# Cross-attention with two key sets: the packing of queries and keys, and the layout of x, residual and result, in long runs

### Which function is being tuned?

```python
residual = hidden_states
seq = encoder_hidden_states.shape[1]
end_pos = seq - NUM_VIP
enc = encoder_hidden_states[:, :end_pos, :]
vip = encoder_hidden_states[:, end_pos:, :]
q = _heads(lin(hidden_states, Wq), HEADS)
k, v = _heads(lin(enc, Wk), HEADS), _heads(lin(enc, Wv), HEADS)
kv, vv = _heads(lin(vip, Wk_vip), HEADS), _heads(lin(vip, Wv_vip), HEADS)
out = _sdpa(q, k, v).transpose(0, 2, 1, 3).reshape(b, sq, d)
vip_out = _sdpa(q, kv, vv).transpose(0, 2, 1, 3).reshape(b, sq, d)
return lin(out, Wo) + VIP_SCALE * lin(vip_out, Wo_vip) + residual
```

### Which lines change?

Heads lie in q_pack and k_pack in the order of their partition group, five in a row, with the chunks turned by one place so that head 15 keeps the last place. A partition group's five chunks (5 x 256 words) are then one 5 KB run on both sides. The stack's order becomes high, high, low, and the two high copies are one transfer of 72 rows. The host lays x out as 128 rows of 5 KB a unit, and tokens are given to partitions in pairs, so a row of the residual and of the result is one run of 4.6 KB.

```diff
+def slot(c):
+    return (c + 1) % CHUNKS
+def place_of(h):
+    return CHUNKS * (h % PARTS) + slot(h // PARTS) if h < HEADS - 1 else h
...
-        KPACKS = 3 * (PARTS + 1) + 1
-        PACKS = 3 * PARTS
+        KPACKS = 2 * PARTS + 3 + 1
+        PACKS = 2 * PARTS
...
-        r_src = dram["x"].rearrange("b (j t p) e -> b j p t e", t=BLK, p=P)
-        y_dst = out.rearrange("b (j t p) e -> b j p t e", t=BLK, p=P)
+        r_src = dram["x"].rearrange("b (j p t) e -> b j p (t e)", t=BLK, p=P)
+        y_dst = out.rearrange("b (j p t) e -> b j p (t e)", t=BLK, p=P)
...
-                sp.dma_start(x_raw[:, 0:FULL, :], src[0:FULL * P].rearrange("(c p) n -> p c n", p=P)).then_inc(x_in, 16)
-                for half in range(2):
-                    sp.dma_start(x_raw[half * REST:(half + 1) * REST, FULL, :], src[FULL * P:D]).then_inc(x_in, 16)
+                sp.dma_start(x_raw[:].rearrange("p c n -> p (c n)"), src).then_inc(x_in, 16)
...
-            def pack(j, b, part):
+            def pack(j, b, a):
...
-                row, src = ((0, q_hi), (2 * HD, q_hi), (HD, q_lo))[part]
-                for a in range(PARTS):
-                    sp.dma_start(words(q_pack[row:row + HD, b, a:a + PARTS * (CHUNKS - 1) + 1:PARTS, :]),
-                                 words(src[a * HD:(a + 1) * HD, :, :])).then_inc(packed[b], 16)
+                high, low = (words(q[a * HD:(a + 1) * HD]).rearrange("p c n -> p (c n)") for q in (q_hi, q_lo))
+                heads = slice(a * CHUNKS, (a + 1) * CHUNKS)
+                sp.dma_start(words(q_pack[0:LOROW, b, heads, :]).rearrange("p h n -> p (h n)"),
+                             high[:, None, :].to_broadcast([HD, PAIRED, CHUNKS * TOK])).then_inc(packed[b], 16)
+                sp.dma_start(words(q_pack[LOROW:MAXROW, b, heads, :]).rearrange("p h n -> p (h n)"), low).then_inc(packed[b], 16)
...
-            for row, src in ((0, k_hi), (HD, k_hi), (2 * HD, k_lo)):
-                for a in range(PARTS):
-                    sp.dma_start(words(k_pack[row:row + HD, a:a + PARTS * (CHUNKS - 1) + 1:PARTS].rearrange("p h b k -> p h (b k)")),
-                                 words(src[a * HD:(a + 1) * HD, :, :])).then_inc(kpacked, 16)
+            k_both = words(q_pack[:, 1, 0:PAIRED * CHUNKS, :]).rearrange("p (t c) n -> p t c n", t=PAIRED)
+            for a in range(PARTS):
+                rows_in, heads = slice(a * HD, (a + 1) * HD), slice(a * CHUNKS, (a + 1) * CHUNKS)
+                sp.dma_start(words(k_pack[0:LOROW, heads]).rearrange("p h b k -> p (h b k)"),
+                             k_both[rows_in].rearrange("p t c n -> p t (c n)")).then_inc(kpacked, 16)
+                sp.dma_start(words(k_pack[LOROW:MAXROW, heads]).rearrange("p h b k -> p (h b k)"),
+                             k_both[rows_in, 0].rearrange("p c n -> p (c n)")).then_inc(kpacked, 16)
```

More of the change, by code:

```diff
@@ L64, in build @@
     S = dram["x"].shape[1]
+    PAIRED = 2
     HD = D // HEADS
@@ L235, in build @@
         SMALLS = 5
-        KPACKS = 3 * (PARTS + 1) + 1
-        PACKS = 3 * PARTS
+        KPACKS = 2 * PARTS + 3 + 1
+        PACKS = 2 * PARTS
+        LOROW = PAIRED * HD
         MAXES = 2
@@ L281, in load_x @@
             def load_x(j, b):
-                src = x_src[BATCHES * j + b] if isinstance(j, int) else x_src[bass.ds(BATCHES * j + b, 1)].rearrange("o c n -> (o c) n")
-                sp.dma_start(x_raw[:, 0:FULL, :], src[0:FULL * P].rearrange("(c p) n -> p c n", p=P)).then_inc(x_in, 16)
-                for half in range(2):
-                    sp.dma_start(x_raw[half * REST:(half + 1) * REST, FULL, :], src[FULL * P:D]).then_inc(x_in, 16)
+                u = BATCHES * j + b
+                src = x_src[u] if isinstance(j, int) else x_src[bass.ds(u, 1)].rearrange("o p n -> (o p) n")
+                sp.dma_start(x_raw[:].rearrange("p c n -> p (c n)"), src).then_inc(x_in, 16)
             def pack_last(j, b):
@@ L294, in pack_last @@
                 sp.wait_ge(qlo_rdy, CHUNKS * u + SHARED)
-                for row, src in ((0, q_hi), (2 * HD, q_hi), (HD, q_lo)):
+                for row, src in ((0, q_hi), (HD, q_hi), (LOROW, q_lo)):
                     sp.dma_start(words(q_pack[row:row + HD, b, HEADS - 1, :]),
-                                 words(src[PARTS * HD:PARTS * HD + LASTR, 0:SHARED, :])).then_inc(last_packed[b], 16)
-            def pack(j, b, part):
+                                 words(src[PARTS * HD:PARTS * HD + LASTR, 1:CHUNKS, :])).then_inc(last_packed[b], 16)
+            def pack(j, b, a):
                 u = BATCHES * j + b
-                if part == 0:
+                if a == 0:
                     sp.wait_ge(qhi_rdy, CHUNKS * (u + 1))
                     sp.wait_ge(qlo_rdy, CHUNKS * (u + 1))
-                row, src = ((0, q_hi), (2 * HD, q_hi), (HD, q_lo))[part]
-                for a in range(PARTS):
-                    sp.dma_start(words(q_pack[row:row + HD, b, a:a + PARTS * (CHUNKS - 1) + 1:PARTS, :]),
-                                 words(src[a * HD:(a + 1) * HD, :, :])).then_inc(packed[b], 16)
+                high, low = (words(q[a * HD:(a + 1) * HD]).rearrange("p c n -> p (c n)") for q in (q_hi, q_lo))
[3 more added lines that the diff above has]
+                sp.dma_start(words(q_pack[LOROW:MAXROW, b, heads, :]).rearrange("p h n -> p (h n)"), low).then_inc(packed[b], 16)
             def bring_max(j, b):
@@ L350, in load_residual @@
                 reach(sp, y_out, 16 * u)
-                src = r_src[b, j] if isinstance(j, int) else r_src[b, bass.ds(j, 1)].rearrange("o p t e -> (o p) t e")
-                sp.dma_start(resid[:], src).then_inc(res_in, 16)
+                src = r_src[b, j] if isinstance(j, int) else r_src[b, bass.ds(j, 1)].rearrange("o p n -> (o p) n")
+                sp.dma_start(resid[:].rearrange("p t e -> p (t e)"), src).then_inc(res_in, 16)
             def store(j, b):
                 sp.wait_ge(y_rdy, 4 * (BATCHES * j + b + 1))
-                dst = y_dst[b, j] if isinstance(j, int) else y_dst[b, bass.ds(j, 1)].rearrange("o p t e -> (o p) t e")
-                sp.dma_start(dst, resid[:]).then_inc(y_out, 16)
+                dst = y_dst[b, j] if isinstance(j, int) else y_dst[b, bass.ds(j, 1)].rearrange("o p n -> (o p) n")
+                sp.dma_start(dst, resid[:].rearrange("p t e -> p (t e)")).then_inc(y_out, 16)
             def unit(j, b, last):
@@ L414, in _ @@
             sp.wait_ge(klo_rdy, 1)
-            for row, src in ((0, k_hi), (HD, k_hi), (2 * HD, k_lo)):
-                for a in range(PARTS):
-                    sp.dma_start(words(k_pack[row:row + HD, a:a + PARTS * (CHUNKS - 1) + 1:PARTS].rearrange("p h b k -> p h (b k)")),
-                                 words(src[a * HD:(a + 1) * HD, :, :])).then_inc(kpacked, 16)
-                sp.dma_start(words(k_pack[row:row + HD, HEADS - 1].rearrange("p b k -> p (b k)")),
-                             words(src[PARTS * HD:PARTS * HD + LASTR, 0:SHARED, :])).then_inc(kpacked, 16)
+            k_both = words(q_pack[:, 1, 0:PAIRED * CHUNKS, :]).rearrange("p (t c) n -> p t c n", t=PAIRED)
[5 more added lines that the diff above has]
+                             k_both[rows_in, 0].rearrange("p c n -> p (c n)")).then_inc(kpacked, 16)
+            for row, t in ((0, 0), (HD, 1), (LOROW, 0)):
+                sp.dma_start(words(k_pack[row:row + HD, HEADS - 1]).rearrange("p b k -> p (b k)"),
+                             k_both[PARTS * HD:PARTS * HD + LASTR, t, 1:CHUNKS]).then_inc(kpacked, 16)
             sp.wait_ge(marks_rdy, 1)
@@ L440, in _ @@
                     cols = slice(n * HALF, (n + 1) * HALF)
-                    sp.dma_start(y_dst[END[1], END[0], :, t, cols], resid[:, t, cols]).then_inc(y_out, 16)
+                    at = slice(t * D + n * HALF, t * D + (n + 1) * HALF)
+                    sp.dma_start(y_dst[END[1], END[0], :, at], resid[:, t, cols]).then_inc(y_out, 16)
             sp.wait_ge(y_out, 16 * (BATCHES * STEPS + 3))
@@ L490, in guide @@
                 bank = q_bank[GUIDE_AT[first][i]]
-                mm = pe.matmul(bank[:, 0:PARTS * KEYS], q_hi[0:SIZES[c], c, t * P:(t + 1) * P],
-                               k_diag[0:SIZES[c], b, c, :, :], start=True, stop=True)
+                mm = pe.matmul(bank[:, 0:PARTS * KEYS], q_hi[0:SIZES[c], slot(c), t * P:(t + 1) * P],
+                               k_diag[0:SIZES[c], b, slot(c), :, :], start=True, stop=True)
                 if c == CHUNKS - 1:
@@ L516, in scores @@
                 for a in range(2):
-                    mm = pe.matmul(s_bank[k % 2][:, a, :], k_pack[:, 2 * k + a, b, :], q_pack[0:QROWS, b, 2 * k + a, :],
+                    at = place_of(2 * k + a)
+                    mm = pe.matmul(s_bank[k % 2][:, a, :], k_pack[:, at, b, :], q_pack[0:QROWS, b, at, :],
                                    start=True, stop=True)
@@ L879, in split_x @@
                 u = BATCHES * j + b
-                act.wait_ge(x_in, 48 * (u + 1))
+                act.wait_ge(x_in, 16 * (u + 1))
```

(20 more changed lines are left out.)

### Where does the old version spend its time?

The page is one execution under the profiler, slowest core; times in us unless marked ns, Lnnn a source line. Parts: engine busy times, 40 slices in busy tenths (PEclk is TensorE's granted clock), DMA queues, the critical chain, the costliest instruction groups (busy, mean ns, idle before and its releaser), DMA issues.

```text
span 565.6 us, 11046 instructions
## 1 busy us (share of the span) xinstructions
PE 498.2 (88%) x3460; PEld 462.9 (82%) x3460; DVE 348.7 (62%) x739; ACT 294.7 (52%) x585; POOL 293.2 (52%) x253
## 2 busy tenths in 40 slices
PE   7999598799989898989898989898989989795847
PEld 5574576699889897979898989898989979794847
DVE  0454167658567776758685858685867677483451
ACT  0330276738466665647473838383746565363620
POOL 2442346946547473827474647474655656271711
PEclk9999699899989999989998999999898999797678
DMA  8965945345647474755656565746474848365232
GB/s 259 324 178 127 267 103 134 100 109 148 169 112 184 130 180 131 169 144 142 169 128 155 135 157 139 164 138 146 121 179 112 189 121 181 83 135 134 60 79 82
DMA packets 71927, 83.65 MB, mean 148 GB/s; under 512 B 5919, under 2 KB 59683, under 8 KB 71907
## 3 DMA queue, kind: packets, MB, share of 16 engines
q1 hardware_dynamic: 71907, 83.39, 57.6%
HBM read 30.68 MB, written 9.44 MB: 71 GB/s over the span
## 4 chain that ended last, share of the span: by engine, by line
PE 33%; SPq 28%; DMA 17%; issue 7%; DVE 6%; ACT 4%; POOL 3%; ACTq 0%; DVEq 0%; POOLq 0%
SPq L307 15%; PE q_bank L472 14%; DMA q_pack<-q_lo 7%; PE o_bank L583 7%; DMA q_pack<-rows 6%; SPq L296 5%; PE v_bank L529 4%; PE s_bank L517 3%; SPq L331 2%; DVE r_pair L1086 2%; DMA raw_q<-in_wq 2%; PE q_bank L491 2%; ACT p_hi L907 2%; SPq L417 1%; PE o_bank L544 1%
## 5 line engine op out<-in xcount | busy, mean ns | idle before, releaser
L794 POOL TENSOR_TENSOR p_lo<-p_raw,p_hi 128x512 fp32r<-128x512 f32 x128 | 165.0, 1290 | 205.2 <-ACT p_hi L907 205.1
L472 PE MATMUL q_bank<-x_hi,wq_hi 128*117 128x256 f32 (+1 forms) x400 | 120.1, 302 | 1.2 <-POOL wq_lo L816 0.6
L472 PE MATMUL q_bank<-x_hi,wq_lo 128*117 128x256 f32 (+1 forms) x400 | 114.2, 293 | 0.0
L906 ACT ACTIVATE p_raw<-s_bank 128x512 f32<-128x512 f32 x128 | 76.4, 597 | 72.5 <-PE s_bank L517 37.3
L1072 DVE TENSOR_TENSOR o_raw<-v_bank,o_raw 36x512 f32<-36x512 f32 x128 | 86.1, 691 | 37.4 <-ACT o_raw L916 35.3
L1059 DVE TENSOR_REDUCE neg_max<-q_bank 128x3 f32<-128x360 f32 (+1 forms) x160 | 88.4, 553 | 29.8 <-PE q_bank L495 15.3
L583 PE MATMUL o_bank<-wo_hi,ot_hi 128*128 128x288 f32 x310 | 96.3, 311 | 7.9 <-POOL ot_lo L802 4.4
L472 PE MATMUL q_bank<-x_lo,wq_hi 128*117 128x256 f32 (+1 forms) x320 | 94.4, 295 | 0.0
L583 PE MATMUL o_bank<-wo_lo,ot_hi 128*128 128x288 f32 x310 | 91.4, 300 | 0.0
L916 ACT COPY o_raw<-v_bank 46x512 f32<-46x512 f32 x128 | 73.6, 576 | 27.1 <-PE v_bank L529 25.6
L517 PE MATMUL s_bank<-q_pack,k_pack 112*128 112x256 f32 x256 | 53.4, 304 | 36.7 <-issue 20.2
(11 more groups left out here) (110 smaller groups left out, 889.3 us busy)
## 6 DMA issues: line engine op xcount, KB each, us to landing
q_pack<-q_hi SPq DMA_DIRECT2D x96, 180.0 KB
resid<-in_x SPq DMA_DIRECT2D x16, 576.0 KB, 4.0
q_pack<-q_lo SPq DMA_DIRECT2D x48, 180.0 KB
out<-resid SPq DMA_DIRECT2D x15, 576.0 KB, 6.6
x_raw<-in_xt SPq DMA_DIRECT2D x16, 512.0 KB, 5.4
o_all<-o_raw SPq DMA_DIRECT2D x64, 128.0 KB
o_all<-o_raw SPq DMA_DIRECT2D x48, 64.0 KB
x_raw<-in_xt SPq DMA_DIRECT2D x32, 64.0 KB, 3.8
```

The lines of the kernel that those rows point to most:

```text
L472: mm = pe.matmul(bank[0:m, 0:TOK], w[0:k, kk, at:at + m], x[0:k, kk, :], start=(n == 0), stop=(n == len(terms) - 1))
L794: nc.gpsimd.tensor_tensor(p_lo[:, k % RING], p_raw[:, k % RING], p_hi[:, k % RING], ALU.subtract).then_inc(plo_rdy, 1)
L906: nc.scalar.activation(p_raw[:, k % RING], s_bank[k % 2][:], ACT.Exp, scale=SCALE)
```

### How long did it take before?

| what | value |
|---|---|
| time, median of 3 | 571.55 us (569.33 to 575.36) |
| the profiled execution | 567.41 us, span 565.6 us |
| TensorE busy | 498.2 us (88%) |
| VectorE, ScalarE, GpSimd busy | 348.7, 294.7, 293.2 us |
| chain that ended last | PE 33%, SyncE's queue 28%, DMA 17% |
| of it, packing the queries (L307) | 15% |
| DMA packets | 71,927, 83.65 MB; 59,683 of them under 2 KB |
| a residual's load of 576 KB, issue (288.09 us) | 0.39 us |

### What happened to the run time?

Run time went up by 0.59%.

The changed kernel takes 575.51 us (median of 20 runs, 569.30 to 581.59), the kernel before 572.19 us in 20 runs beside it. The ratio is 1.0059, 95% interval 1.0036 to 1.0083: the change made the kernel 0.6% slower. I had forecast 554 us.

A forecast was written before the change was run, and what follows sets the result against it. It took SyncE's queue of packing issues to hold back the scores, with TensorE next; 15 us over 14 units plus 4 us at the start gave 571.5 - 19 = 552.5, stated as 554 us, range 543 to 566.

The forecast's parts named there:

- Five microseconds of issue removed per unit, so the packs land some three earlier: SyncE's queue in the loop: 9 x 0.9 - 6 x 0.5 = 5 us less issue, packs landing some 3 us earlier.
- The landing of 5.7 us: In the loop, the row maxima's transfers, queued behind the packing transfers on SyncE, take 5.71 us to land.
- The rival that I named: Packing in the loop: uneven DMA engine load lands packs 2 us later in 14 units, about 595 us; slower: 6%.
- The clock: TensorE in the loop: clock falls to 0.94 in more units, giving back 1.6 us in each of those.
- The start: Key packing before the loop: 12 issues become 9 shorter ones, gaining 4 us of TensorE's 8.6 us idle.
- A wait of 2.1 us a unit at the scores: TensorE at the loop's scores: 2.1 us a unit of issue and waiting for the maxima's transfer, expected to go.
- my 1.1: Gain per unit in the loop remaining after the clock's charge: about 1.1 us, 15 us over 14 units.

### Why was the prediction wrong?

**The main cause.** A pack is a transfer that restacks queries into q_pack, and a unit's scores wait for the packs and for the row maxima's transfers behind them. When these land was set by the bytes in front of the DMA engines, and hardly by SyncE's issues, so fewer issues brought nothing: with the bytes of the low packs cut to a fifth and every transfer kept, the maxima landed 1.85 us earlier and the kernel before took 538.37 us (0.9474). What made it a small loss is the order of the packs. The change put the transfers that read the same 36 partitions behind one another: the double transfer of a group's high queries, then its low queries, then the next group. The DMA engines then moved the packs more slowly. The same six transfers, of the same sizes, with each low pack taken from another group than the pair ahead of it, took 553.56 us, 0.9773 of the kernel before (0.9714 to 0.9832), where the change as made was 1.0059 (1.0036 to 1.0083). In the traces the last pack landed 13.57 us after the first one's issue with that order, 14.49 us with the change's and 14.14 us before; over these stretches (12 units, bytes of the DMA packets that started in them) the engines moved 190, 172 and 188 GB/s. TensorE's idle time before the scores was 1.03, 2.24 and 1.90 us a unit. The order is enough to turn the sign, but it is not the whole cost: nine packs in 5 KB runs in the old order took 1.0105, where the kernel before with the new layout of x, residual and result took 0.9911, so the packs in long runs cost about 2% in that order too, and no run shows why.

**Five microseconds of issue removed per unit, so the packs land some three earlier.** This was the step that failed, twice over. First, the size: I took 0.5 us for the issue of a pack in long runs, from the residual's transfer at 0.39 us. An issue of 36 or 72 rows of 5 KB took 0.76 and 0.82 us at the head of a unit, as long as one of 36 rows of five 1 KB runs (0.83). Run length hardly entered here; only the number of transfers fell. Second, and worse, the issues did not set the landing. The last pack's issue is over 9.11 us after the first one's start before and 9.05 us in the changed kernel, and the packs land 5.0 and 5.4 us after that. They stand in a backlog of the DMA engines. Nor could the maxima have gone out earlier: ScalarE has them ready only 8.9 us after the first pack in the kernel before (9.1 in the changed one), so their transfer was held back by the packs' issues by some 0.2 us, and not by 3. The proof is in the bytes: with nine transfers as before but the three low packs of a unit cut to a fifth (432 of 1620 KB less), the maxima were issued at 9.33 us, 0.17 us before their old time, and landed 1.85 us earlier; the kernel took 538.37 us, ratio 0.9474. The same cut in the changed kernel, where it takes bytes alone and no runs, gave 537.52 us, ratio 0.9457. With equal bytes the issues made no difference: six were over after 8.14 us and nine after 8.93 us, and the maxima landed at 14.27 and 14.18 us. The landing of 5.7 us that I read as the price of late issues was for a good part that backlog: a transfer of 32 KB took longer than the residual's 576 KB (4.0 us by the profile's page), and from the maxima's first issue to their landing it was 6.5 us before and 4.9 with the fewer bytes.

**Where the freed issue time went.** Into longer issues. In the changed kernel the heads' transfer (128 KB of attention results, between the first group's packs and the second's) took 2.60 us to issue (0.63 before), the maxima's first 2.23 us (0.69 before), in the mean of 11 units. SyncE issues nothing else meanwhile. Around such a hold-up the engines even ran short; windows of 1 us of the changed kernel (length, busy times of the engines, clock, DMA share, GB/s):

```profile
266.20:267.20 1.00, 1.00 (x10) 1.00 (x9) 0.02 (x1) 0.94 (x2) 0.45 (x1) 1.00 0.76 189
267.20:268.20 1.00, 1.00 (x11) 1.00 (x10) 0.97 (x2) 0.00 (x0) 0.84 (x1) 1.00 0.29 87
268.20:269.20 1.00, 1.00 (x10) 1.00 (x9) 1.00 (x4) 0.75 (x2) 0.00 (x0) 1.00 0.46 88
...
271.20:272.20 1.00, 1.00 (x10) 0.95 (x9) 0.37 (x2) 0.21 (x1) 1.00 (x2) 1.00 0.73 206
272.20:273.20 1.00, 1.00 (x10) 1.00 (x9) 0.79 (x2) 0.73 (x2) 1.00 (x1) 1.00 0.72 230
```

The hold-up at the heads' transfer is not what cost the time: it was 2.42 us in the kernel of 537.52 us too, and with the low packs rotated it stayed (2.40 us), and so did the hole behind it (a DMA share of 0.33 from 290.2 to 291.2 us), at 553.56 us. In the last two rows, with hardly anything but packs in flight, the share of the sixteen DMA engines is 0.72 to 0.73, near 12 of 16. The Trainium skill, "DMA: Bandwidth & Descriptors", section "Why a DMA increments its semaphore by 16 and not by 1", says that a transfer runs on the largest number of engines up to 16 that divides the slowest dimension of both sides. For 36 and 72 rows that is 12, and the trace agrees: each pack has 13 updates of its semaphore, twelve engines and one for the rest. The share alone would not show it: from 296 to 299 us of the kernel before, whose packs have 13 updates too, it is 0.83 to 0.86, and it can pass 1 (1.08 in one window of the changed kernel), so the packets' times overlap in it. The rival that I named, that 5 KB runs load the engines unevenly, is not what happened: the packs ran on twelve engines before as well (13 updates each), and they landed 0.35 us later than before, not 2.

**What order does to the engines** was in no step of mine. With nine packs in 5 KB runs, high, high and low of one group after another took 1.0214 of the kernel before, and the old order, all groups of one kind before the next kind, 1.0105 (intervals 1.0157 to 1.0271 and 1.0038 to 1.0172). The double transfer, which I counted as a gain, was one: it took the first of these from 1.0214 to 1.0059. What in the memory makes neighbours on the same partitions slow is argued only. The Trainium skill, "SBUF — State Buffer", section "Door 1: The DMA port swizzle", puts partitions 0 to 63 on eight DMA ports and 64 to 127 on the eight others; with it, a pair from partitions 0 to 35 and a low pack from 72 to 107 use different halves, and two from 0 to 35 the same one. But the rotated order has also 36 to 71 beside 0 to 35, which by that section share a half for the most part. The Trainium skill, "SBUF — State Buffer", section 'Can I just issue two DMAs to hit both halves?', has only 6% measured for two transfers at once, one from partition 0 and one from 64, over a single one; here the packs' stretch went from 172 to 190 GB/s, 10%. No run separates the ports from another reason.

**The clock.** I charged 1.6 us to every unit that would fall to 0.94, as a price of the shorter waits. The sign was wrong: from 131 to 490 us the granted clock, a mean over stretches at 2.4 GHz (1.00) and at 1.2 GHz, was 0.97 in both kernels, and 0.99 in those with short waits, the one with the other order (553.56 us) and the ones with fewer bytes (537.52 and 538.37 us), where TensorE was busier. In the loop the clock fell to 1.2 GHz six times before and seven times in the changed kernel, each time during a wait of 1.9 us or more before the scores or within 2 us of its end; it fell twice with the other order and never with the fewer bytes. The Trainium skill, "TensorE: Matmul & The Clock Gate", section "HAM oscillation — how this bites in real kernels", tells of a matmul kernel whose waits for a DMA between stretches of matmuls, when they are long enough, drop the clock; these runs agree that it falls with such waits.

**The start.** Of TensorE's 8.6 us of idle time between 22 and 64 us I took 4 us as gained; it became 9.4 us. Twelve key transfers became nine, but from the first of them to the first pack of head 15 it was 13.2 us (33.26 to 46.44) where it had been 12.5 (31.95 to 44.49). And all of it began late: the query weights' load landed at 22.86 us instead of 21.54, by more than TensorE's idle time grew. This is of one execution each, and no run changed the start alone.

**What was right.** A wait of 2.1 us a unit at the scores, held back by the packing, was there to be had: with the fewer bytes it went to 0.1 us and the time to 538 us. The step that was to win it, cheaper issues, did not. The layout of x, residual and result alone, on the kernel before, gave 0.9911 (0.9867 to 0.9955). And the forecast of 554 us is what the change measures once its low packs come from other groups (553.56), with a period 1.13 us a unit shorter than before against my 1.1; that the numbers meet is luck, since that gain came from the order, and I had charged a clock that did not fall and credited a start that did not come.

### What carries over to other kernels?

Before counting on fewer or cheaper transfer issues, compare when the last one is issued with when it lands: if some microseconds lie between, the DMA engines have a backlog, and here only fewer bytes or a better order moved the landing. Look also at when the data of the last transfer is ready: an issue freed before that moment frees nothing behind it. When a loop over transfers is turned around to make long runs, look at which partitions neighbouring transfers touch, and alternate them; here that order alone was worth 2.8% (1.0059 to 0.9773). Time the halves of such a change apart, since here one gained 0.9%, and the other, if the two add, lost 1.5%.

### What did the runs show of the hardware that I had not expected?

- The issue of a DMA can take 2 to 3 us on SyncE's queue with no semaphore to wait for: 2.97 us for a transfer of 128 rows of 1 KB behind two packs of 5 KB runs, 0.60 us for the same one behind three packs of 1 KB runs, though 540 KB of packs had just been issued in both. In 5 KB runs but in the old order (high packs of three groups ahead of it) it took 0.71 us. What holds the issue up is open; the bytes alone are not it.
- Between 130 and 480 us the quick packets of 5 KB take 196 ns (5th percentile; 26 GB/s on their engine) and those of 1 KB 46 ns (22 GB/s). While packs run their means are 299 ns in the changed kernel and 71 ns in the one before, 17 and 14 GB/s: under load a packet loses more than the run length gives.
- The maxima's two transfers (32 KB each) end 1.9 to 2.0 us after the last pack in both kernels. Each has three updates of its semaphore, which by the rule cited above are two engines and one for the rest. That they stand behind the packs on these two is argued only.
- Moving one transfer of 128 KB behind the packs changed one kernel by -2.4% (1.0059 to 0.9819) and the other by +2.5% (1.0249).
